# Attention a turns probabilities bank by bank, the norm uses one activation table, and attention b weighs half of its values one step later

**Profile.** How to read it: one execution, slowest core, us unless ns; L and a number is a source line. 1 busy time by engine, 2 the same in 40 slices (tenths; PEclk the granted TensorE clock), 3 DMA queues, 4 the chain that set the end, 5 groups by cost and what they waited for, 6 DMA issues and landing times. The chain is left out here.

```text
span 2914.9 us, 45065 instructions
## 1 busy us (share of the span) xinstructions
PE 2763.5 (95%) x15401; PEld 2338.3 (80%) x15401; DVE 1867.8 (64%) x3781; ACT 1391.4 (48%) x3418; POOL 794.2 (27%) x725
## 2 busy tenths in 40 slices
PE   6899999999999998999889999999999999999999
PEld 5687778777777877888678888888888888887887
DVE  6677767777777675444666766666666676665443
ACT  5676666666665564333344444444444444443332
POOL 2455666666666651100112101010101020000000
PEclk8999999999999999999989999999999999999999
DMA  5333222322232303100003101011201020002000
GB/s 183 107 114 130 99 90 84 112 88 80 96 101 93 104 25 134 37 1 1 1 1 80 37 22 37 23 37 22 37 11 49 1 59 1 1 12 109 15 15 29
DMA packets 94017, 166.00 MB, mean 57 GB/s; under 512 B 10160, under 2 KB 50656, under 8 KB 93792
## 3 DMA queue, kind: packets, MB, share of 16 engines
q1 hardware_dynamic: 93792, 163.12, 18.0%
HBM read 141.85 MB, written 21.23 MB: 56 GB/s over the span
## 5 line engine op out<-in xcount | busy, mean ns | idle before, releaser
L1501 POOL TENSOR_TENSOR ab_w_lo<-ab_w_raw,ab_w_hi 128x1024 fp32r<-128x1024 f32 x16 | 40.3, 2518 | 932.9 <-ACT ab_w_hi L1496 932.9
L1764 ACT ACTIVATE ab_prob<-psum,ab_ng 128x512 f32<-128x512 f32 x256 | 176.3, 689 | 220.0 <-DVE ab_ng L1853 216.6
L1770 ACT ACTIVATE ab_pt_hi<-psum 128x512 fp32r<-128x512 f32 x256 | 139.3, 596 | 186.3 <-PE psum L1649 186.1
L305 DVE TENSOR_TENSOR ffn_hid<-ffn_gate,psum 128x512 f32<-128x512 f32 x88 | 60.5, 687 | 218.0 <-PE psum L84 213.6
L648 POOL TENSOR_SCALAR aa_prob<-aa_prob,aa_ri 128x128 f32<-128x128 f32 (+3 forms) x256 | 136.8, 546 | 223.8 <-DVE aa_ri L1230 223.8
L84 PE MATMUL psum<-g_xt_hi,aa_xs 128*128 128x512 f32 x512 | 194.2, 424 | 1.0 <-DVE g_xt_lo L1145 1.0
L1867 DVE TENSOR_TENSOR ab_pt_lo<-psum,ab_pt_hi 128x512 fp32r<-128x512 f32 x256 | 164.4, 683 | 44.1 <-ACT ab_pt_hi L1770 43.9
L1850 DVE TENSOR_REDUCE ab_mx<-psum 128x1 f32<-128x512 f32 x256 | 175.5, 686 | 0.6 <-DVE ab_ng L1853 0.6
L1016 ACT ACTIVATE aa_prob<-psum,aa_mx 128x128 f32<-128x128 f32 (+3 forms) x256 | 132.4, 523 | 74.8 <-DVE aa_mx L1224 74.4
L84 PE MATMUL psum<-ab_xt_hi,ab_w_hi 128*128 128x512 f32 x384 | 154.2, 402 | 4.5 <-DVE ab_xt_lo L149 4.5
L84 PE MATMUL psum<-ab_pt_hi,ab_v_hi 128*128 128x256 f32 x512 | 149.2, 291 | 7.5 <-DVE ab_pt_lo L1867 7.2
(11 more groups left out here) (296 smaller groups left out, 9335.1 us busy)
## 6 DMA issues: line engine op xcount, KB each, us to landing
aa_xs<-xt_dram SPq DMA_DIRECT2D x112, 512.0 KB, 4.1
aa_z_raw<-in_w SPq DMA_DIRECT2D x66, 256.0 KB, 4.3
w_dram<-g_w SPq DMA_DIRECT2D x33, 256.0 KB, 4.7
xt_dram<-aa_xs SPq DMA_DIRECT2D x16, 512.0 KB, 3.9
wt_a<-w_dram SPq DMA_DIRECT2D x6, 768.0 KB, 12.5
wt_b<-w_dram SPq DMA_DIRECT2D x6, 768.0 KB, 11.7
aa_stage<-in_Wo SPq DMA_DIRECT2D x16, 256.0 KB, 2.7
ab_w_raw<-in_wq_codes SPq DMA_DIRECT2D x8, 512.0 KB, 3.6
```

Of the source, the lines that this page charges most:

```text
L305: ve.tensor_tensor(hid[:, i % 2, :], gate[:, i % 2, :], x_bank(i, 1), ALU.mult).then_inc(s_hid.sem)
L1764: ac.activation(prob[:, t % 2, :], b_sc[t % 2][:, :], ACT.Exp, bias=ng[:, t:t + 1], scale=SCALE, accum_out=rs[:, t:t + 1]).then_inc(s_exp.sem)
L1770: ac.activation(pt[0][:, :, t * P:(t + 1) * P], b_t[t % 2][:, :].rearrange("p (j t) -> p j t", j=TPB), ACT.Copy).then_inc(s_thi.sem)
```

**Timings so far.**

| what | value |
|---|---|
| median of three | 2916.77 us (2914.21 to 2918.69) |
| the profiled execution's own time | 2916.7 us |
| its span in the profile | 2914.9 us |
| TensorE busy (PE) | 2763.5 us, 95% |
| VectorE busy (DVE) | 1867.8 us, 64% |
| ScalarE busy (ACT) | 1391.4 us, 48% |
| GpSimd busy (POOL) | 794.2 us, 27% |
| mean granted TensorE clock | 0.984 |
| TensorE busy in 120 to 300 us | 171.81 of 180 |
| TensorE and VectorE busy in 300 to 600 us (attention a) | 279.62 and 221.04 of 300 |
| in 600 to 900 us (attention a) | 281.61 and 214.77 of 300 |
| in 2000 to 2300 us (attention b) | 297.28 and 201.87 of 300 |

**Computes.**

```python
x = x + attn_a(layernorm(x))   # 16 heads of 128, 4 key/value heads
x = x + ffn(layernorm(x))      # weights quantised to -1, 0, 1
x = x + attn_b(layernorm(x))   # 16 heads of 128, weights = codes * scales, biases
x = x + ffn(layernorm(x))      # the same weights again

# attn_a, for each head (groups of 4 query heads share one key and value head)
o_gla[t] = softmax(q[t]) @ S[t];  S[t] = S[t-1] * exp(log_sigmoid(k[t]) / 16)[:, None] + softmax(k[t])[:, None] * v[t][None, :]
y = softmax(causal(rope(q) @ rope(k).T * 128**-0.5)) @ v
out = (0.5 * y + 0.5 * o_gla) @ Wo

# attn_b, for each head
out = softmax(q @ k.T / sqrt(128)) @ v @ wo + bo

# ffn
w = clip(round(w / (mean(abs(w)) + 1e-8)), -1, 1)
out = (sigmoid(x @ w1.T) * (x @ w2.T)) @ w3.T

# layernorm
(x - mean) / sqrt(var + 1e-5)
```

**Patch.** In attention a, the past blocks of several heads go into one bank: 4 heads in chunk 1, 2 heads in chunk 2, 1 in chunk 3, and each bank is split at once. The blocks on the diagonal are turned apart from the past ones, behind the query projection, which is no longer cut in two. Feed-forward weights are quantised in two pieces in chunk 0 and one in chunk 3, instead of one piece in each of chunks 0, 1 and 3. VectorE makes the low half of the turned gated keys ahead of its work on the linear part. The norm's inverse deviation is exp(-0.5 ln(var + eps)) with one correction step on VectorE, from the table that the rest of attention uses; the second group's deviations come one step later, and three of the four constants are converted one step later. The pieces of Wo for the first key/value head are split earlier. In attention b, from the second pass on, the weighing of the second half (256 tokens) of a step is moved into the next step, behind its query projection, and the output projection behind the next scores.

```diff
     def deviations(self, ac, q):
+
         ac.wait_ge(self.s_mv.sem, self.s_mv.at(TPB * q + TPB - 1))
         four = slice(TPB * q, TPB * q + TPB)
-        ac.activation(self.sd[:, four], self.mv[:, four, 1], ACT.Sqrt, bias=self.eps[:, 0:1]).then_inc(self.s_sd.sem)
+        ac.activation(self.sd[:, four], self.mv[:, four, 1], ACT.Ln, bias=self.eps[:, 0:1]).then_inc(self.s_log.sem)
+        ac.wait_ge(self.s_log.sem, self.s_log.at(q))
+        ac.activation(self.sd[:, four], self.sd[:, four], ACT.Exp, scale=-0.5).then_inc(self.s_sd.sem)
 
     def inverse(self, ve, q):
+
+        four = slice(TPB * q, TPB * q + TPB)
+        y, part = self.sd[:, four], self.st[:, four, 0]
         ve.wait_ge(self.s_sd.sem, self.s_sd.at(q))
-        four = slice(TPB * q, TPB * q + TPB)
-        ve.reciprocal(self.rstd[:, four], self.sd[:, four]).then_inc(self.s_rstd.sem)
+        ve.scalar_tensor_tensor(out=part, in0=self.mv[:, four, 1], scalar=LN_EPS, in1=y, op0=ALU.add,
+                                op1=ALU.mult).then_inc(self.s_part.sem)
+        ve.wait_ge(self.s_part.sem, self.s_part.at(q, 0))
+        ve.tensor_tensor(part, part, y, ALU.mult).then_inc(self.s_part.sem)
+        ve.wait_ge(self.s_part.sem, self.s_part.at(q, 1))
+        ve.tensor_scalar(part, part, -0.5, 1.5, ALU.mult, ALU.add).then_inc(self.s_part.sem)
+        ve.wait_ge(self.s_part.sem, self.s_part.at(q, 2))
+        ve.tensor_tensor(self.rstd[:, four], part, y, ALU.mult).then_inc(self.s_rstd.sem)
...
-        z_made = dict(zip([s for s in range(MEAN + 2, S) if (s + 5) % TPB != 3], range(PIECES)))
+        z_made = dict(zip([(s, y) for s in range(MEAN + 2, S) for y in {0: (0, 1), 3: (0,)}.get(s % TPB, ())], range(PIECES)))
...
+        def share(s):
+
+            return (0, 4, 2, 1)[s % TPB]
+
+        def fills(s, h):
+
+            return share(s) > 0 and h % share(s) == share(s) - 1
...
-            turned += [("p", s, h) for h in range(GRP)] if has(s) and s % TPB > 0 else []
+            turned += [("p", s, h) for h in range(GRP) if fills(s, h)] if has(s) else []
             turned += [("n", s + 7)] if 0 <= s + 7 < TILES else []
             turned += [("g", s + 1)] if has(s + 1) else []
             turned += [("t",)] if s == MEAN else []
-            turned += [("w", z_made[s])] if s in z_made else []
+            turned += [("w", z_made[s, 0])] if (s, 0) in z_made else []
...
+            turned += [("w", z_made[s, 1])] if (s, 1) in z_made else []
...
-                def turn_probs(s, h):
+                def turn_past(s, h):
+                    c = s % TPB
+                    if c > 0:
+                        first = h - h % share(s)
+                        full = first + share(s) - 1
+                        bank = t_bank("p", s, full)
+                        pe.wait_ge(s_norm.sem, s_norm.at(s, h))
+                        if h == first:
+                            pe.wait_ge(*t_free("p", s, full))
+                        for j in range(c):
+                            col = (j * share(s) + h - first) * P
+                            ins = pe.transpose(bank[:, col:col + P], prob[:, h, j * P:(j + 1) * P], g.ident[:, :])
+                        if h == full:
+                            ins.then_inc(s_tp.sem)
+
+                def turn_own(s, h):
                     c = s % TPB
                     pe.wait_ge(s_norm.sem, s_norm.at(s, h))
-                    if c > 0:
-                        bank = t_bank("p", s, h)
-                        pe.wait_ge(*t_free("p", s, h))
-                        for j in range(c):
-                            ins = pe.transpose(bank[:, j * P:(j + 1) * P], prob[:, h, j * P:(j + 1) * P], g.ident[:, :])
-                        ins.then_inc(s_tp.sem)
                     if h == 0:
                         pe.wait_ge(s_lnm.sem, s_lnm.at(s))
                     pe.transpose(b_d[:, h * P:(h + 1) * P], prob[:, h, c * P:(c + 1) * P], g.ident[:, :]).then_inc(s_tpd.sem)
...
-                pe.wait_ge(s_con_c.sem, 4)
+                pe.wait_ge(s_con_c.sem, 1)
                 for s in STEPS:
                     k, r = part(s)
                     if has(s + 1):
                         turn_queries(s + 1)
                     if has(s):
-                        turn_probs(s, 0)
+                        turn_past(s, 0)
+                        if share(s) > 1:
+                            turn_past(s, 1)
                     if has(s + 2):
-                        project_q(s + 2, (0, 1))
+                        project_q(s + 2)
                     if has(s):
-                        turn_probs(s, 1)
-                    if has(s + 2):
-                        project_q(s + 2, (2, 3))
-                    if has(s):
-                        turn_probs(s, 2)
+                        if share(s) == 1:
+                            turn_past(s, 1)
+                        turn_own(s, 0)
+                        turn_own(s, 1)
+                        turn_past(s, 2)
+                        turn_own(s, 2)
+                        if share(s) != 1:
+                            turn_past(s, 3)
+                            turn_own(s, 3)
                     if has(s + 1):
                         scores(s + 1, (0, 1))
                     if has(s):
-                        turn_probs(s, 3)
+                        if share(s) == 1:
+                            turn_past(s, 3)
+                            turn_own(s, 3)
...
+                ac.preload_act_table_set(TABLE)
                 norm.deviations(ac, 0)
-                ac.preload_act_table_set("natural_log_exp_and_others")
...
+                    if s == -4:
+                        norm.deviations(ac, 1)
+                    if has(s) and share(s) > 1:
                         turn_probs(s, 1)
                     if r == 2:
...
-                    if s == -5:
-                        norm.deviations(ac, 1)
-                        ac.preload_act_table_set("natural_log_exp_and_others")
...
                 def turn_probs(s, h):
-                    c = s % TPB
-                    if c > 0:
-                        dst = [x[:, :].rearrange("p (j h t) -> p j h t", j=TPB, h=GRP)[:, 0:c, h, :] for x in pt]
+                    c, w = s % TPB, share(s)
+                    if fills(s, h):
+                        dst = [x[:, :].rearrange("p (j n) -> p j n", j=TPB)[:, 0:c, (h + 1 - w) * P:(h + 1) * P] for x in pt]
                         ve.wait_ge(s_pthi.sem, s_pthi.at(s, h))
-                        ve.tensor_tensor(dst[1], t_bank("p", s, h)[:, 0:c * P].rearrange("p (j t) -> p j t", j=c), f32(dst[0]),
+                        ve.tensor_tensor(dst[1], t_bank("p", s, h)[:, 0:c * w * P].rearrange("p (j n) -> p j n", j=c), f32(dst[0]),
                                          ALU.subtract).then_inc(s_plo.sem)
 
...
                         turn_keys(k)
+                    if r == 3:
+                        turn_gated_keys(k)
                     if has(s + 1):
                         linear(s + 1)
-                    if r == 3:
-                        turn_gated_keys(k)
...
+        def deferred(s):
+
+            return s >= STEPS and s % STEPS != STEPS - 1
...
+                    if deferred(s - 1):
+                        weigh_values(s - 1, 1)
+                    if h == 0 and b > 0 and not deferred(s - 1):
                         project_out(p, b - 1)
                     turn_probs(s, 0)
                     turn_probs(s, 1)
                     scores(s, (2, 3))
+                    if h == 0 and b > 0 and deferred(s - 1):
+                        project_out(p, b - 1)
                     if s + 1 < ALL:
...
-                    weigh_values(s, 1)
+                    if not deferred(s):
+                        weigh_values(s, 1)
...
-                    normalise(s, (2, 3))
+                    for t in (2, 3):
+                        if late:
+                            project_out(p, b - 1, (t - 2,))
+                        normalise(s, (t,))
+                    if late:
+                        project_out(p, b - 1, (2, 3))
```

More of the change, by code:

```diff
@@ L32 @@
 GATE_CLAMP = 85.0
+TABLE = "natural_log_exp_and_others"
 W_COLS = KC * FFN
@@ L106, in __init__ @@
         self.s_sd = ph.tally(name + "_sd", fours)
+        self.s_log = ph.tally(name + "_log", fours)
+        self.s_part = ph.tally(name + "_part", [(q, i) for q, in fours for i in range(3)])
         self.s_rstd = ph.tally(name + "_rstd", fours)
@@ L375, in attention_a_phase @@
         z_sums = sb("z_sums", [P, 3, FC])
-        z_total, z_mean, z_above, z_below = (sb(n, [P, 3]) for n in ("z_total", "z_mean", "z_above", "z_below"))
+        z_small = sb("z_small", [P, 4, 3])
+        z_total, z_mean, z_above, z_below = (z_small[:, i, :] for i in range(4))
         PIECES, MEAN = 3 * FC, FC + 1
         z_read = {s: range(3 * s, 3 * s + 3) for s in range(FC)}
-        z_made = dict(zip([s for s in range(MEAN + 2, S) if (s + 5) % TPB != 3], range(PIECES)))
```

(93 more changed lines are left out.)

**After the run.** The edit saved 1.4% of the run time.

The changed kernel takes 2877.35 us (median of 4, 2876.25 to 2881.04) against 2917.73 us (median of 4) for the kernel before: ratio 0.9857, 95% interval 0.9834 to 0.988, or 40 us less. The range held it; the predicted 2886 us was 9 us too slow.

What follows compares the result with a forecast made beforehand. The prediction took TensorE to bound the kernel, with 151 us of waits to win. From 2916.8 us it took 25 (attention a), 3 (start) and 3 (attention b), giving about 2886 us, range 2865 to 2906.

Steps and rivals of the forecast that it cites:

- TensorE bounds the kernel, so the change can only win what it waits, 151 us: Whole kernel: TensorE is busy 2763.5 of 2914.9 us, so only its 151 us of waits can be won.
- Deferring the weighing covers 3 of 7.2 us: Attention b: deferring the second weighing covers 3 us of 7.2 us in 33 waits on the turned probabilities.
- 39 us of attention a's waits are attacked, 14 come back, 25 stay: Attention a's steady part: waits of 39 us are attacked, about 14 us return as TensorE waits elsewhere, 25 us stay won.
- The bank is free long before, because several heads share one or the whole projection stands in front of head 1: Attention a, turning past probabilities: shared banks (chunks 1, 2) or the whole query projection first (chunk 3) remove 29.1 us of waits.
- The 15.6 us on the gated queries is not attacked and will grow: Attention a: the 15.6 us wait on gated queries stays and lengthens, as TensorE arrives earlier and VectorE is 72% busy.
- At worst two pieces in one step cost 4 us in each of 12 steps: Attention a, chunk 0: two weight pieces stall TensorE 4 us in each of 12 steps, ending near 2935 us; slower 0.04.
- The start saves 3 us: Kernel start: later second deviations and one kept table save 4 us, less about 1 us for four VectorE operations.

**Why the prediction was right, and where its sum was wrong.**

The outcome, 40 us less, has two main causes of about equal size. In attention b the weighing of the second half was moved behind the next query projection, and the output projection behind the next scores: with these two alone undone, attention b took 1240.9 us between its first and last weighing instead of 1226.2 (the kernel 10 us more by the ratios to the kernel before). In attention a the new order of turning on TensorE is worth 16 us by the ratios, part of it by the clock: with the old order put back alone the kernel took 2898.15 us, ratio 0.9912 against 0.9857. Moving the feed-forward pieces may be worth some 5 us more, which is not clear of the noise, and the start 4 to 7 us.

The predicted 2886 us came near for a reason that the prediction did not have. Its sum had 25 us for attention a, 3 for the start and 3 for attention b, 31 in all; the marks show 17.4, 4.2 and 15.4, 37 in all. Attention a gave 8 us less and attention b 12 us more, and the two errors offset each other. That is luck.

**"TensorE bounds the kernel, so the change can only win what it waits, 151 us."** Right in direction, and the range held. But the prediction took idle time in the profile for the whole of what TensorE waits, and that was the step that failed.

**"Deferring the weighing covers 3 of 7.2 us."** The mechanism, a wait on the turned probabilities that later weighing covers, was right and the term mis-sized: 15.4 us between the marks. The rows of waits show only part of a short wait, because the profile models where a matmul ends. Here is one in the kernel before, TensorE's timeline, where the number behind the start is the booked length:

```profile
1761.15 0.39 PE L84 MATMUL psum<-ab_k_lo,ab_q_hi 128*128 128x512 f32 x1
1761.38 0.40 PE L84 MATMUL psum<-ab_k_hi,ab_q_lo 128*128 128x512 f32 x1
1761.96 0.39 PE L84 MATMUL psum<-ab_pt_hi,ab_v_hi 128*128 128x256 f32 x1 [0.18 <-DVE ab_pt_lo L1867]
```

and the same weighing where the moved order puts it, behind the query projection, in the kernel after:

```profile
1739.70 0.40 PE L85 MATMUL psum<-ab_xt_lo,ab_w_hi 128*128 128x512 f32 x1
1739.94 0.39 PE L85 MATMUL psum<-ab_xt_hi,g_w 128*128 128x512 f32 x1
1740.17 0.28 PE L85 MATMUL psum<-ab_pt_hi,ab_v_hi 128*128 128x256 f32 x1
```

A matmul of 512 columns is booked 0.39 to 0.40 us, but the next one can start 0.23 us after it. Before the change the weighing started 0.58 us after its predecessor: it lost 0.35 us, and the row books 0.18, because the first 0.16 us fall inside the booked length. By the starts of all matmuls between the marks, what is lost over the usual distance for such a pair is 12.0 us before and 3.6 after where the weighing begins behind keys by queries, 12.1 and 7.5 among the output projections, 5.5 and 2.6 within the weighing: together 15.9 us less, against the 15.4 between the marks. The second of these three belongs to the output projections, which were moved too. All rows of waits in 1135 to 2915 us add up to 42.3 us before and 34.4 after, only 7.9 us less. The Trainium skill (TensorE: Matmul & The Clock Gate, "Single matmul latency") gives (398 + N) / 2.4 ns for a single bf16 matmul of N columns at full clock, which makes an estimate of 379 ns for 512 columns; the booked 0.39 us of these fp32r matmuls is near it.

**"39 us of attention a's waits are attacked, 14 come back, 25 stay."** Attacked as said: 29.1 us on the turned queries became 9.8, the 7.4 on the gated keys and the 2.5 on the linear part went away. More came back, in new waits: 14.0 us on the copy of the second piece in chunk 0, 7.3 on the normalised probabilities. So the term was too large, 25 us against 17.4 between the marks. At the turning of the past blocks alone TensorE waits 41.5 us in the whole run, before 41.9. Reading only these two sums one would say that the turning bought nothing; undoing it cost 16 us. The alternative to it is not the old kernel but one in which the other changes meet the old order, and there the same waits came to 48.4 us. The rows of the kernel after and of the one with the old order put back, whole run, with the idle time behind the second bar:

```profile
L827 PE MATMUL psum<-g_ident,aa_prob 128*128 128x128 f32 x384 | 69.7, 281 | 41.5 <-ACT g_w L1106 14.0 <-POOL aa_prob L678 11.6 <-DVE aa_qt_lo L1265 9.8
L829 PE MATMUL psum<-g_ident,aa_prob 128*128 128x128 f32 x384 | 77.3, 284 | 48.4 <-DVE aa_qt_lo L1261 28.9 <-ACT g_w L1104 15.7 <-DVE aa_decay L1215 2.1
```

**"The bank is free long before, because several heads share one or the whole projection stands in front of head 1."** Of these two reasons the second does most of it. With a bank for each head but the new order kept (whole query projection ahead of head 1, diagonal blocks behind it), the ratio was 0.9861 against 0.9857. There the wait on the turned queries was 11.6 us, with the old order 28.0. So the order frees the bank, with the whole projection, 12 matmuls of 0.23 us, between the turned queries and head 1; the packing adds between 0 and 7 us, in spite of 80 operations fewer on ScalarE and on VectorE each. The place of the diagonal blocks was not undone apart from the projection.

**"The 15.6 us on the gated queries is not attacked and will grow."** Wrong: it fell to 2.1 us. 15.2 us of it, in 11 waits, stood in front of the gates, because the feed-forward piece of chunk 1 stood between the turned gated queries and the gates in the order of the two banks, so that the gates needed the gated queries' bank. With the piece put back, 13.6 us of this wait returned; with the piece in the same chunk but behind the gates it was 0.9 us, and the kernel took 8 us less (2878.22 against 2885.78 us, one batch). This should have been read from the order of the turns: the diff took the pieces out of just that chunk.

**"At worst two pieces in one step cost 4 us in each of 12 steps."** They cost 14.0 us in 11 waits, 1.3 us each, nearly what the gates gave back; hence only some 5 us net for the pieces. The placement behind the gates had 8.2 us of this wait and a ratio of 0.9846, not clear of the changed kernel's.

**"The start saves 3 us."** The first product with Wo starts at 87.9 us instead of 92.1, 4.2 us earlier, and in the six other kernels with the new start at 85.1 to 88.3. Which part of the new start gives it (the one table, the later deviations, the later constants, the earlier pieces of Wo) was not tried.

**What the sum left out: the clock.** In the records of the granted clock, TensorE was at 1.2 GHz instead of 2.4 for 27 us between the first and last product with Wo before the change, 14 us after it, 34 us with the old turning put back. At most half of such time is lost, an estimate of 14, 7 and 17 us. So 7 us of attention a's 17.4, and 10 of the 26 between the kernels with the new and the old turning, can be the clock's. Most of the turning's worth is not the clock's, as single executions show: the fastest with the old turning, at a mean granted clock of 0.989, took 2892.3 us, one of the changed kernel at 0.988 took 2876.3 us. The kernel before took 6 us more in the first of these two batches, so 10 to 16 us are left. The least time at the lower clock in attention a, 10 us, is in the kernel with the least idle time there (49 us, the pieces behind the gates), and the three kernels with the old turning have the most of both (27 to 41 us, and 67 us idle); but no run here had the clock apart from the waits. The other part fits the waits of 120 to 1135 us, 63.4 before and 51.2 after, 12 us less.

**What stays open.** With turning and pieces both as before, attention a's steps took 1052.5 us between the marks, 11.8 more than in the kernel before, though by the ratio (0.9934) nearly all that the start and attention b gave was there. That profiled execution was the slowest of its four, 7 us above their median. TensorE was at the lower clock for 41 us there, 14 more than in the kernel before, of which half, 7 us, can be lost; its idle time between the marks was the same, 67 us. Whether one of the remaining parts (Wo's pieces earlier, gated keys ahead of the linear part) costs attention a the rest was not tried, nor how attention b's gain divides between the moved weighing and the moved output projection.

**What to carry to other kernels.**

When an engine is 95% busy, don't take the idle rows for all that it waits: compare the distance between the starts of two instructions with the usual distance for that pair; a wait too short for the idle column can come dozens of times. Where a few banks are handed round in a fixed order, write the order down and look two turns back for each user: one inserted or moved turn decides whom the others wait for. And undo parts from the new kernel, not only compare sums of waits between two traces: waits that replace each other hide what a part is worth.

**What the runs showed of the hardware that was not expected.**

The profile books a 512-column matmul at full clock as 0.39 us though the next starts 0.23 us after it, so a wait of up to 0.16 us leaves no idle time, and a longer one is shown 0.16 us short (0.35 us lost, 0.18 shown). TensorE's booked busy time fell by 9.5 us with the same 15401 matmuls; between the marks of attention b, where such short waits went away and 4 us less were spent at the lower clock, it fell by 9.4. And time at the lower clock differs between schedules of the same work: 34 us with the old turning and 14 us with the new one, between the same marks of attention a.
